# A new order of the vector work in a blocked Householder reduction, with two columns formed by ScalarE

**Profiler page.** The page is one execution under the profiler, slowest core; times in us unless marked ns, Lnnn a source line. Parts: engine busy times, 40 slices in busy tenths (PEclk is TensorE's granted clock), DMA queues, the critical chain, the costliest instruction groups (busy, mean ns, idle before and its releaser), DMA issues. The chain is left out here.

```text
span 6305.9 us, 93584 instructions
## 1 busy us (share of the span) xinstructions
PE 4643.2 (74%) x28558; PEld 2856.8 (45%) x28558; DVE 4095.2 (65%) x22275; ACT 864.8 (14%) x2171; POOL 687.0 (11%) x3141
## 2 busy tenths in 40 slices
PE   6399999999999999999998989990000000678888
PEld 2166666665565566666666444440000000454444
DVE  3644544555555555555777999999999888234555
ACT  1100000000000000000000212220000000015555
POOL 0011111111111111112333000000000000000000
PEclk9699999999999988888999999995555555898887
DMA  1000000000000000000000000000000000000000
GB/s 38 26 1 1 1 1 1 2 1 1 1 1 1 1 1 1 1 1 1 1 1 1 1 0 1 1 1 0 1 1 0 1 1 6 3 0 6 9 7 9
DMA packets 30024, 21.18 MB, mean 3 GB/s; under 512 B 2672, under 2 KB 28784, under 8 KB 29552
## 3 DMA queue, kind: packets, MB, share of 16 engines
q1 hardware_dynamic: 29552, 15.80, 0.8%
HBM read 11.61 MB, written 4.19 MB: 3 GB/s over the span
## 5 line engine op out<-in xcount | busy, mean ns | idle before, releaser
L237 PE MATMUL bank<-below,ones 128*128 128x512 f32 x3060 | 1508.4, 605 | 0.0
L1777 PE MATMUL bank<-stats,ones 128*128 128x1 f32 x2 | 0.6, 346 | 1052.4 <-DVE stats L1105 1052.4
L237 PEld LDWEIGHTS bank<-below,ones 128*128 128x128 f32 x3060 | 535.2, 202 | 275.5 <-issue 275.5
L295 PEld LDWEIGHTS bank<-QX,v_col 128*128 128x128 f32 x2550 | 350.1, 198 | 481.3 <-DVE QX L424 434.2
L350 DVE TENSOR_SCALAR sc<-bank 128x1 f32<-128x1 f32 x510 | 80.5, 158 | 735.6 <-ACT sc L225 695.7
L1777 PEld LDWEIGHTS bank<-stats,ones 128*128 128x128 f32 x2 | 0.5, 309 | 1052.6 <-issue 1052.6
L295 PE MATMUL bank<-QX,v_col 128*128 128x2 f32 x2550 | 362.7, 254 | 136.9 <-DVE QX L424 133.8
L807 PE MATMUL bank<-junk,fm 128*128 128x512 f32 x1024 | 460.3, 592 | 0.0
L222 ACT ACTIVATE arena<-bank 128x128 f32<-128x128 f32 x383 | 106.3, 278 | 2291.1 <-PE bank L251 2291.1
L1048 DVE SCALAR_TENSOR_TENSOR arena<-arena,w1raw 128x4 f32<-128x4 f32 x2048 | 358.6, 217 | 0.6
L251 PE MATMUL bank<-X,PW 128*32 128x128 f32 x7392 | 337.4, 282 | 13.2 <-DVE X L450 8.0
(11 more groups left out here) (440 smaller groups left out, 8764.2 us busy)
## 6 DMA issues: line engine op xcount, KB each, us to landing
xs<-in_x SPq DMA_DIRECT2D x32, 256.0 KB, 3.1
out_dram<-arena SPq DMA_DIRECT2D x16, 256.0 KB, 2.3
adj<-in_adj SPq DMA_DIRECT2D x1, 1024.0 KB, 5.7
junk<-in_level_masks SPq DMA_DIRECT2D x1, 896.0 KB, 4.8
arena<-in_L_gnn_alpha_train SPq DMA_DIRECT2D x1, 256.0 KB, 2.8
arena<-in_L_gnn_b SPq DMA_DIRECT2D x4, 64.0 KB, 5.4
arena<-in_L_gnn_W SPq DMA_DIRECT2D x1, 192.0 KB, 2.2
w1raw<-in_L_gnn_W SPq DMA_DIRECT2D x1, 128.0 KB, 5.2
```

The lines of the kernel that those rows point to most:

```text
L237: e.matmul(bank[7][:, 0:width], ones[:, :], below[:, 0, 0:width], start=True, stop=True)
L295: mm = e.matmul(dots[:, 0:2], v_col[:, t:t + 1].to_broadcast([P, P]), QX[:, par, t, 0:2], start=(t == ph), stop=(t == T - 1))
```

**Timings so far.**

| | before |
|---|---|
| median of 3 runs | 6324.21 us (6321.54 to 6332.79) |
| the profiled execution's own time | 6307.57 us |
| its span | 6305.9 us |
| mean granted clock of TensorE over the span | 0.853 |
| TensorE busy (matmul) | 4643.2 us, 74% |
| VectorE busy | 4095.2 us, 65% |
| ScalarE busy | 864.8 us, 14% |
| GpSimd busy | 687.0 us, 11% |
| matmuls of `keep_warm` | 3060, 1508.4 us |

**Computes.**

```python
deg = jnp.sum(A, axis=0) + jnp.sum(A, axis=1) - jnp.diagonal(A)
d_inv_sqrt = jnp.where(deg > 0, jax.lax.rsqrt(deg), 0.0)
L = jnp.diag(deg) - A
L_norm = d_inv_sqrt[:, None] * L * d_inv_sqrt[None, :]
_, U = jnp.linalg.eigh(L_norm)
agg = jnp.einsum('mn,bnd->bmd', U.T, features)
h = jax.nn.relu(agg @ W1 + b1)
out = h @ W2 + b2
return jnp.einsum('nm,bmd->bnd', U, out)
```

**Change tried.** With two or more live tiles, TensorE no longer forms the diagonal entry (`alpha`) in a matmul of its own, but VectorE takes it from the sums of the pairs; and VectorE does root, sign, products, norm, sum, reflector, QX and only then the reciprocals, `v_low` and `x_low`. With one live tile, TensorE forms the pairs ahead of the columns, and ScalarE forms `v_col` and `x_low`, with a multiplier column RM from VectorE. The widths of the fillers change. Cut to its core:

```diff
-        FILL_T = ((512, 512), (512, 512), (512, 512), (512, 256))
-        FILL_END = ((512,), (512,), (256,), (256,))
+        FILL_T = ((512, 384), (512, 384), (512, 384), (512,))
+        FILL_END = ((), (), (256,), (320,))
...
         def house_scalar(e):
...
                 e.activation(ROOT, aa, ACT.Sqrt, bias=tiny[:, :]).then_inc(h_root, 1)
+                if not by_rows(ph):
+                    if n > FIRST + 1:
+                        e.wait_ge(h_v, j)
+                    e.wait_ge(h_nb, n)
+                    e.activation(v_col[:, ph:T], eye[:, ph:T, n], ACT.Identity, scale=nEp[:, n:n + 1],
+                                 bias=PW[:, ph, 0, 0:1]).then_inc(h_qs, 1)
+                    e.wait_ge(h_qx, 2 * n - FIRST)
+                    e.activation(x_low[:, ph:T], QX[:, par, ph:T, 0], ACT.Identity, scale=RM,
+                                 bias=nudge[:, n + 1 - ph * P:n + 2 - ph * P]).then_inc(h_qs, 1)
...
         def house_tensor(e):
...
                     e.wait_ge(h_sq, n)
-                    e.matmul(early[:, 0:1], ones[:, :], AC, start=True, stop=True)
-                    e.matmul(early[:, 1:2], eye[:, ph, n:n + 1].to_broadcast([P, P]), PW[:, ph, 0, 0:1], start=True,
-                             stop=True).then_inc(h_dot, 1)
+                    e.matmul(early[:, 0:1], ones[:, :], AC, start=True, stop=True).then_inc(h_dot, 1)
...
(one tile: the pair matmuls, with their h_t, move ahead of those of cols, with their h_q)
...
                 e.wait_ge(h_p, n)
+                if not by_rows(ph):
+                    e.wait_ge(h_qs, 2 * n - FIRST - 1)
...
         def house_vector(e):
...
-            def root(e, n, ph, NB):
...
+            def sign(e, n, alpha):
+                e.wait_ge(h_al, n)
                 e.tensor_scalar(SGN, alpha, 0.0, -0.5, ALU.is_lt, ALU.add).then_inc(h_sgn, 1)
-                e.reciprocal(RA, aa).then_inc(h_sgn, 1)
+
+            def excess(e, n, aa):
+                e.reciprocal(RA, aa).then_inc(h_off, 1)
                 e.wait_ge(h_root, n)
+                e.wait_ge(h_off, 2 * n - 1)
+                e.tensor_scalar(OFF, ROOT, ROOT, RA, ALU.mult, ALU.mult).then_inc(h_off, 1)
+
+            def norm(e, n, NB):
                 e.wait_ge(h_sgn, 2 * n - 1)
-                e.tensor_tensor(HALF, ROOT, SGN, ALU.mult)
+                e.tensor_tensor(HALF, ROOT, SGN, ALU.mult).then_inc(h_sgn, 1)
+                e.wait_ge(h_off, 2 * n)
                 e.wait_ge(h_sgn, 2 * n)
-                e.tensor_scalar(OFF, ROOT, ROOT, RA, ALU.mult, ALU.mult).then_inc(h_off, 1)
-                e.wait_ge(h_off, n)
                 e.scalar_tensor_tensor(out=NB, in0=OFF, scalar=3.0, in1=HALF, op0=ALU.subtract, op1=ALU.mult).then_inc(h_nb, 1)
...
+                now = cols[:, 2 * ph:2 * T].rearrange("p (t x) -> p t x", x=2)
+                alpha = pick[:, 0:1] if by_rows(ph) else pick[:, 1:2]
                 if by_rows(ph):
-                    reflector(e, n, h, NB)
-                    scales(e, n, alpha, NB)
-                    lows(e, n, h)
+                    e.wait_ge(h_root, n)
+                    excess(e, n, early[:, 0:1])
+                    sign(e, n, alpha)
                     if k:
...
(the products of the pairs, as before)
...
+                    norm(e, n, NB)
                 else:
+                    sign(e, n, alpha)
+                    excess(e, n, pick[:, 0:1])
+                    norm(e, n, NB)
                     if k:
...
(the products of the pairs, one tile, as before)
...
-                    reflector(e, n, h, NB)
+                    scales(e, n, alpha, NB)
                 if k:
                     e.wait_ge(h_prod, inner(n))
                     e.tensor_reduce(corr[:, :, h], take, AX.X, ALU.add).then_inc(h_corr, 1)
-                if not by_rows(ph):
+                if by_rows(ph):
+                    if n > 1:
+                        e.wait_ge(h_v, n - 1)
+                    reflector(e, n, h, NB)
                     scales(e, n, alpha, NB)
+                else:
+                    inverses(e, n)
                 e.wait_ge(h_q, n)
...
(QX, columns 0 and 2, as before)
...
+                if not by_rows(ph):
+                    e.wait_ge(h_rec, n)
+                    e.tensor_scalar(RM, below[:, ph, n:n + 1], RN, None, ALU.mult).then_inc(h_qx, 1)
+                e.wait_ge(h_qx, n if by_rows(ph) else 2 * n - FIRST - 1)
                 e.scalar_tensor_tensor(out=QX[:, par, h, 1], in0=QX[:, par, h, 2], scalar=NB, in1=QX[:, par, h, 0],
                                        op0=ALU.mult, op1=ALU.add).then_inc(h_p, 1)
+                if by_rows(ph):
+                    inverses(e, n)
+                    lows(e, n, h)
...
(x_low and its nudge, as before)
...
+                else:
+                    lows(e, n, h)
+                    e.wait_ge(h_qs, 2 * n - FIRST)
                 e.wait_ge(h_vq, n)
                 if not by_rows(ph):
-                    lows(e, n, h)
-                e.scalar_tensor_tensor(out=x_low[:, h], in0=QX[:, par, h, 0], scalar=RN, in1=below[:, h, n], op0=ALU.mult,
-                                       op1=ALU.mult).then_inc(h_low, 1)
...
+                    e.wait_ge(h_low, 2 * FIRST + n)
                 e.scalar_tensor_tensor(out=PW[:, h, 0, 0], in0=v_low[:, h], scalar=dots[:, 0:1], in1=x_low[:, h], op0=ALU.mult,
                                        op1=ALU.subtract).then_inc(h_a, 1)
```

More of the change, by code:

```diff
@@ L105, in program @@
         stats = sb("stats", 3)
-        sc = sb("sc", 10)
-        SGN, ROOT, RN, KA, MD, RA, HALF, OFF, AC = (sc[:, i:i + 1] for i in (0, 1, 2, 4, 5, 6, 7, 8, 9))
+        sc = sb("sc", 11)
+        SGN, ROOT, RN, KA, MD, RA, HALF, OFF, AC, RM = (sc[:, i:i + 1] for i in (0, 1, 2, 4, 5, 6, 7, 8, 9, 10))
         RR = sc[:, 2:4]
@@ L154, in program @@
         prod = slot(3, 4 * T * NBLK)
-        rowsum = slot(4, P)
+        rowsum, nudge = (slot(4, 2 * P)[:, P * k:P * (k + 1)] for k in range(2))
+        FIRST = (T - ROWS + 1) * P - 1
         diag, DH = (slot(4, 3 * N)[:, N * k:N * (k + 1)] for k in (1, 2))
@@ L187, in house_gpsimd @@
                 if n < NH:
[L189 to L192, removed]
+                    e.wait_ge(h_q, n)
                     nx = slice((n + 1) // P, T)
@@ L214, in turned @@
         def turned(n):
-            return inner(n) - (inner((T - ROWS + 1) * P - 1) if ROWS <= T else 0)
+            return inner(n) - inner(FIRST)
         def house_scalar(e):
@@ L276, in house_tensor @@
                     mm.then_inc(h_al, 1)
+                    if k:
+                        e.wait_ge(h_w, j)
+                        e.wait_ge(h_v, j)
+                        for t in live:
+                            e.matmul(pairs[:, 0, :, 0:1 + k], a_of(t), PW[:, t, :, 0:1 + k], start=(t == ph), stop=(t == T - 1))
+                        e.matmul(pairs[:, 1, :, 0:1 + k], eye[:, ph, n:n + 1].to_broadcast([P, P]), PW[:, ph, :, 0:1 + k],
+                                 start=True, stop=True).then_inc(h_t, 1)
                     if new:
@@ L326, in house_vector @@
             e.memset(tiny[:, :], 1e-30)
+            e.tensor_scalar(nudge, ident[:, :], -NUDGE, None, ALU.mult)
             e.memset(rows[:, 0:P], 0.0).then_inc(s_X0, 1)
@@ L341, in lengths @@
                                            op1=ALU.mult, accum_out=AC).then_inc(h_sq, 1)
-            def root(e, n, ph, NB):
[L345 to L349, removed]
+            def sign(e, n, alpha):
+                e.wait_ge(h_al, n)
                 e.tensor_scalar(SGN, alpha, 0.0, -0.5, ALU.is_lt, ALU.add).then_inc(h_sgn, 1)
-                e.reciprocal(RA, aa).then_inc(h_sgn, 1)
+            def excess(e, n, aa):
+                e.reciprocal(RA, aa).then_inc(h_off, 1)
                 e.wait_ge(h_root, n)
+                e.wait_ge(h_off, 2 * n - 1)
+                e.tensor_scalar(OFF, ROOT, ROOT, RA, ALU.mult, ALU.mult).then_inc(h_off, 1)
+            def norm(e, n, NB):
                 e.wait_ge(h_sgn, 2 * n - 1)
-                e.tensor_tensor(HALF, ROOT, SGN, ALU.mult)
+                e.tensor_tensor(HALF, ROOT, SGN, ALU.mult).then_inc(h_sgn, 1)
+                e.wait_ge(h_off, 2 * n)
                 e.wait_ge(h_sgn, 2 * n)
-                e.tensor_scalar(OFF, ROOT, ROOT, RA, ALU.mult, ALU.mult).then_inc(h_off, 1)
-                e.wait_ge(h_off, n)
                 e.scalar_tensor_tensor(out=NB, in0=OFF, scalar=3.0, in1=HALF, op0=ALU.subtract, op1=ALU.mult).then_inc(h_nb, 1)
-                return alpha
             def reflector(e, n, h, NB):
-                if by_rows(n // P) and n > 1:
-                    e.wait_ge(h_v, n - 1)
                 e.wait_ge(h_nb, n)
@@ L367, in scales, with inverses @@
             def scales(e, n, alpha, NB):
+                e.wait_ge(h_nb, n)
                 e.tensor_scalar(NG[:, 1, n:n + 1], alpha, NB, NB, ALU.add, ALU.mult).then_inc(h_den, 1)
             def lows(e, n, h):
+                e.wait_ge(h_am, n)
+                e.wait_ge(h_rec, n)
```

(56 more changed lines are left out.)

**Predicted.** The prediction took the reduction's 510 dependent steps to last as long as their chain between TensorE and VectorE. Gains of 319, 122 and 10 us, together about 450 us, gave 5,880 us, between 5,790 and 6,060.

**Outcome.** Run time went up by 1.3%.

| | median | runs | against before |
|---|---|---|---|
| before | 6322.88 us | 4 (6316.89 to 6332.79) | |
| after | 6401.54 us | 4 (6393.45 to 6418.65) | 1.0126, 95% interval 1.0099 to 1.0154 |

The kernel is slower by about 79 us. The profiled execution took 6409.53 us (span 6407.8); TensorE's mean granted clock fell from 0.853 to 0.752.

What follows compares the result with a forecast made beforehand.

Steps and rivals of the forecast that it cites:

- the change drops that closing filler ... about 0.55 us a step: Three- and four-tile steps of the reduction: dropping the filler at the step's end saves about 0.55 us a step.
- The clock as the way to be slower, 6,600 us at a chance of 0.05: TensorE, given fewer filler columns, falls to half clock in all three stages: some 6,600 us; slower at 0.05.
- 1.7 us from the end of the pair sums to the third column of QX: Three-tile step, VectorE's reordered chain: third column near 1627.4 instead of 1628.34, 0.9 us gained.
- 1.25 us on average over 255 steps: 319 us: Three- and four-tile steps: average gain of dropped filler and shorter chain, smaller with few columns in a block; 319 us.
- 0.95 us over 128 steps: 122 us: Two-tile steps, where the closing filler stays: a gain of 0.95 us a step, 122 us.
- With one tile ... 10 us: One-tile steps: new multiplier column and longer closing filler take back most of what ScalarE relieves; 10 us gained.
- The forecast's 5,880 us: Whole kernel: predicted time after gains of together about 450 us, between 5,790 and 6,060 us.

**Why the prediction was wrong on the time.**

**Main cause.** The change took 640 of 1,536 filler columns out of each step of the four- and three-tile stages (the closing 512, and 128 ahead of the dots). The granted clock of TensorE fell there from 0.98 and 0.99 to 0.59 and 0.70, and the stages took 1223 and 935 us instead of 963 and 882. With only the closing filler put back, the clock was 0.99 in both, the stages took 857 and 760 us, and the kernel 5868.2 us, 0.9295 of before (interval 0.9266 to 0.9323). So leaving out the closing filler cost 541 us in these stages, more than the 229 us that the new order, with 128 filler columns fewer ahead of the dots, gave there with it.

**The step that failed: "the change drops that closing filler ... about 0.55 us a step", booked as a gain.** The sum took the filler's price at an unchanged clock. The price itself was about right: at the same place in the block (k = 3) and at the full clock, a three-tile step took 5.58 us with the filler put back and 5.07 us without, 0.51 us. But without it few steps ran at the full clock: of 117 three-tile steps 11 took less than 5.5 us, 66 took 6.75 to 6.77 us with the clock changing within the step, and 27 took more than 8.5 us. With four tiles 68 of 107 steps took 10.1 to 10.6 us; at k = 9 one took 10.53 us at the low clock, where the kernel before took 7.03 us.

**The clock as the way to be slower, 6,600 us at a chance of 0.05.** The mechanism was the right one; its weight was wrong. The rows read beforehand held a warning: the granted clock was 0.86 with two tiles, where the closing filler was half as wide, and 1.00 with three. The price assumed half clock in all three stages; it came out at 0.59, 0.70 and, with two tiles, where the closing filler stayed, 0.97, and the kernel at 6401.54 us.

**"1.7 us from the end of the pair sums to the third column of QX".** Right: 1.60 us with the closing filler put back (1472.87 to 1474.47, in the step at the same place in the block). From the row products to that column the step went from 4.73 to 3.69 us, 1.04 us less where 0.9 us was forecast.

**"1.25 us on average over 255 steps: 319 us".** About right where the clock holds, and smaller with few columns in the block, as forecast: a three-tile step went from 6.36 to 5.07 us at k = 3, 1.29 us, and from 7.01 to 5.48 us at k = 29, 1.53 us. It was hardly ever collected, because the clock did not hold. With the closing filler put back, its 0.51 us are paid again and the two stages together gain 229 us (963 + 882 less 857 + 760).

**"0.95 us over 128 steps: 122 us" with two tiles.** Measured 210 us: the term was too small. At the same place in the block (k = 19) and at the full clock the step went from 5.72 to 4.51 us, 1.21 us; and the stage's clock rose from 0.85 to 0.97, which the sum did not count on. That the clock rose because the same closing filler now comes in a shorter step was not tried. (The row products of the two steps start at 2698.77 and 2704.49 us before, at 2561.89 and 2566.40 us after.)

**"With one tile ... 10 us".** Measured 2 us. A step is shorter by 0.14 us (3.61 to 3.47 at k = 27), but the first steps of the stage still ran at the low clock, up to about 3130 us. The first matmul of a step starts at 3122.95, 3128.28, 3131.85 and 3135.19 us: a step takes 5.33 us at the low clock and 3.34 us at the full one. With the closing fillers of 512 columns put back in the earlier stages, this stage took 471 us at a clock of 0.91, 11 us more than before.

**The forecast's 5,880 us and the 5868.2 us with the closing filler put back.** They agree by luck. The forecast took the filler out; the kernel that came near it has the filler in, and gained 229 us with four and three tiles, 212 us with two and lost 11 us with one, where the forecast had gains of 319, 122 and 10 us.

**The old order was not what held the clock.** The kernel before with only the narrower fillers in the four- and three-tile stages took 6784.04 us at clocks of 0.54 and 0.69. With the same widths the new order took 1223 and 935 us in these stages, the old one 1336 and 979: the new order is shorter by 157 us there at a low clock too, at clocks of 0.59 and 0.70.

**Idle time alone was not the cause.** Without the closing filler TensorE stands idle for 0.39 us behind the dots. With two fillers of 2 columns there, which occupied this gap, TensorE was occupied for 972.62 of 980.47 us of the three-tile stage and the clock was 0.67. With 2,048 filler columns ahead of the dots and the gap left open it was 0.98, and 0.91 with four tiles.

**The number of columns alone does not set the clock either.** 1,408 columns held it at 0.99 in both stages when 512 of them stood behind the dots, and at 0.83 when all stood ahead (6222.9 us). Whether the place of the columns, the gap or the length of the step makes this difference stays open. That leaving out the closing filler lowers the clock is shown; by which of its properties the filler holds the clock is not.

**What to carry to other kernels.**

Work whose result nobody reads may be paying for the clock: before cutting it, put two prices on a step, one at each level of the granted clock, and ask which level the rest of the step will get. Make a reordering and a trimming of fillers in separate steps, and read the granted clock of every stage after each: here the reordering with the closing filler kept gave 0.9295 of the time, and without it 1.0126. (Both kernels also have the narrower fillers ahead of the dots; what the order gives without them was not run.) A stage of the same kernel with less filler and a lower clock is a warning, even when it is not the stage being cut. Compare steps at the same place in the block: before, a three-tile step took 6.36 us at k = 3 and 7.01 us at k = 29.

**What was not expected of the hardware.**

The busy share of TensorE did not follow its clock. It was occupied for 823.12 of 882.10 us of the three-tile stage before, at a clock of 0.99, and for 972.62 of 980.47 us, at 0.67, with fillers of 2 columns added to the changed kernel. One step of the latter was occupied for all its 9.63 us at a clock of 0.50. The busy time of the profile is thus no stand-in for the granted clock, which has a column of its own.

A mean clock between the two levels can hide steps in which the clock changes every time. In the changed kernel 66 of 117 three-tile steps took 6.75 to 6.77 us, from the first places in the block to the last, where the kernel before took 6.36 us at k = 3 and 7.01 us at k = 29; the one from 2064.65 us had a mean clock of 0.75.

ScalarE's column operations (L230, 128x1, Identity with a scale and a bias read from SBUF) took 0.39 us each, against 0.26 us for its Sqrt of the same shape with a bias alone. No run here separates the function from the operands.
